# The rows of tiles 2 and 3 loaded on ScalarE's queue, the gate weights second on SyncE's queue

## What was changed

The load of the rows of tiles 2 and 3 (128 KB, one transfer) moves from the second place of SyncE's queue to ScalarE's queue, behind that of tile 1 and ahead of the load of the activation table. The gate weights thereby become second on SyncE's queue, and each load behind them moves up by one. No order of compute steps and no wait is changed.

```diff
@@ -340,7 +340,6 @@
         @block.sync
         def _(sp):
             sp.dma_start(x_rows[:, 0, :], x[0:P, :]).then_inc(landed["x0"], 16)
-            sp.dma_start(x_rows[:, 2:4, :], x[2 * P:4 * P, :].rearrange("(i p) d -> p i d", p=P)).then_inc(landed["x2"], 16)
             sp.dma_start(wg_i[:, :], wg).then_inc(landed["wg"], 16)
             sp.dma_start(wu_i[:, :], wu).then_inc(landed["wu"], 16)
             sp.dma_start(wd_i[:, :], wd).then_inc(landed["wd"], 16)
@@ -568,6 +567,7 @@
             once = Once(act)
             activate, copy = nc.scalar.activation, nc.scalar.copy
             act.dma_start(x_rows[:, 1, :], x[P:2 * P, :]).then_inc(landed["x1"], 16)
+            act.dma_start(x_rows[:, 2:4, :], x[2 * P:4 * P, :].rearrange("(i p) d -> p i d", p=P)).then_inc(landed["x2"], 16)
             nc.scalar.preload_act_table_set("silu_and_others")
 
             def gate_weights(_):
```

## What the kernel has to compute

```python
x = x + 0.5 * ffn(layernorm(x), w_gate, w_up, w_down)
x = x + attn(layernorm(x), Wq, bq, Wk, bk, Wv, bv, ln_g, ln_b, Wo, bo)
x = x + 0.5 * ffn(layernorm(x), w_gate, w_up, w_down)

def ffn(x, w_gate, w_up, w_down):      # int32 weights of 384 x 128, each times 1/127
    gate = einsum('bsd,hd->bsh', x, wg); up = einsum('bsd,hd->bsh', x, wu)
    return einsum('bsh,dh->bsd', silu(gate) * up, wd)

def attn(...):                         # 16 query heads, 4 key/value heads, head size 8, causal,
    ...                                # softmax, then layernorm of the output, ln_g, ln_b, @ Wo + bo
```

## The kernel as it stood

| | us |
|---|---|
| median of 3 runs | 59.53 (59.49 to 59.67) |
| the profiled execution, its own time | 60.15 |
| its span on core 0, the slowest | 58.4 (the eight cores: 57.2 to 58.4) |
| busy: PE, PEld, DVE, ACT, POOL | 52.5, 39.8, 46.7, 38.3, 23.0 |
| chain that ended last: PE, ACT, DMA, DVE | 67%, 10%, 9%, 5% of the span |
| granted TensorE clock, all cores | 1.000 |

### Its profile

How to read it: one execution, slowest core, us unless ns; L and a number is a source line. 1 busy time by engine, 2 the same in 40 slices (tenths; PEclk the granted TensorE clock), 3 DMA queues, 4 the chain that set the end, 5 groups by cost and what they waited for, 6 DMA issues and landing times.

```text
span 58.4 us, 2031 instructions; the slowest of 8 cores (57.2 to 58.4 us)
## 1 busy us (share of the span) xinstructions
PE 52.5 (90%) x827; PEld 39.8 (68%) x827; DVE 46.7 (80%) x135; ACT 38.3 (66%) x83; POOL 23.0 (39%) x57
## 2 busy tenths in 40 slices
PE   1997779999999999999999999999999999679940
PEld 1995579989886766286556455767669946578920
DVE  3356938999889999999999999895666539999930
ACT  1701399136778998998967969979999664504200
POOL 1929890088998949408100000003433901230000
PEclk9999999999999999999999999999999999999999
DMA  0696810000000000000000000000000000001031
GB/s 0 150 116 193 250 40 0 11 0 6 0 0 0 11 0 0 11 0 0 11 0 0 0 11 0 0 0 11 0 0 0 11 0 0 0 0 45 0 89 45
DMA packets 2217, 1.48 MB, mean 25 GB/s; under 512 B 496, under 2 KB 2208, under 8 KB 2208
## 3 DMA queue, kind: packets, MB, share of 16 engines
q1 hardware_dynamic: 1776, 1.16, 8.4%
q10 hardware_dynamic: 432, 0.20, 1.2%
HBM read 1.09 MB, written 0.26 MB: 23 GB/s over the span
## 4 chain that ended last, share of the span: by engine, by line
PE 67%; ACT 10%; DMA 9%; DVE 5%; issue 1%; SPq 1%; POOL 1%
PE banks L370 62%; DMA wg_i<-words 9%; ACT probs L640 4%; PE banks L402 3%; ACT L651 2%; PE banks L552 2%; ACT q_shifted L635 2%; ACT v_diag L627 1%; POOL inner_rstd L878 1%; DVE back_hu L741 1%; ACT wg_s L575 1%; DVE triples L708 1%; ACT q_rows L618 1%; SPq L343 1%; SPq L342 1%
## 5 line engine op out<-in xcount | busy, mean ns | idle before, releaser
L640 ACT ACTIVATE probs<-banks 128x1024 f32<-128x1024 f32 (+1 forms) x20 | 18.1, 953 | 2.5 <-PE banks L370 2.4
L766 DVE TENSOR_REDUCE m_part<-banks 128x4 f16<-128x1024 f32 (+7 forms) x16 | 15.2, 986 | 0.3 <-PE banks L370 0.2
L370 PE MATMUL banks<-probs,v_diag 128*32 128x128 f32 x288 | 9.7, 276 | 0.0
L878 POOL TENSOR_TENSOR ln_rstd<-ln_mv,neg_half 128x1 f32<-128x1 f32 x12 | 6.5, 552 | 6.9 <-DVE ln_mv L713 6.8
L878 POOL TENSOR_TENSOR inner_rstd<-inner_mv,neg_half 128x1 f32<-128x1 f32 x4 | 2.2, 555 | 16.8 <-DVE inner_mv L713 16.8
L370 PEld LDWEIGHTS banks<-probs,v_diag 128*32 128x32 f32 x288 | 7.3, 109 | 1.7 <-issue 1.2
L370 PE MATMUL banks<-k_diag,q_rows 64*128 64x512 f16 (+7 forms) x48 | 7.2, 321 | 0.0
L370 PE MATMUL banks<-q_shifted,k_diag 64*128 64x256 f16 x72 | 6.9, 273 | 0.1
L370 PE MATMUL banks<-warm_zeros 128*128 128x128 f16 x45 | 4.6, 292 | 1.2 <-DVE warm_zeros L663 1.2
L766 DVE TENSOR_REDUCE m_stat<-banks 128x4 f16<-128x128 f32 (+7 forms) x8 | 5.6, 749 | 0.2 <-PE banks L370 0.2
L591 ACT CAST ln_high<-banks 128x128 f16<-128x128 f32 x8 | 1.9, 266 | 5.1 <-PE banks L402 5.1
(11 more groups left out here) (117 smaller groups left out, 120.7 us busy)
## 6 DMA issues: line engine op xcount, KB each, us to landing
wg_i<-words SPq DMA_DIRECT2D x1, 192.0 KB, 5.4
wu_i<-words SPq DMA_DIRECT2D x1, 192.0 KB, 5.4
wd_i<-words SPq DMA_DIRECT2D x1, 192.0 KB, 5.5
x_rows<-words SPq DMA_DIRECT2D x1, 128.0 KB, 4.1
out<-y SPq DMA_DIRECT2D x2, 64.0 KB, 1.5
out<-y ACTq DMA_DIRECT2D x2, 64.0 KB, 1.6
bias_f<-words SPq DMA_DIRECT2D x1, 72.0 KB, 4.3
x_rows<-words SPq DMA_DIRECT2D x1, 64.0 KB, 2.8
```

The costliest lines, as they stand in the source:

```text
L370: return mm(ps, w, x, start=start, stop=True, skip_group_check=True)
L640: return activate(probs[w][:, e, :, 0:n, :].rearrange("p a n c -> p a (n c)"), banks("logits", w, e)[:, :, 0:2 * ROWS * n], ACT.Exp)
L766: return v.tensor_reduce(o, banks("scores", t, c)[:, :, 0:WIDE * (z - a)].rearrange("p a (u b k) -> p a b u k", b=IN_PAIR, k=KB), AX.XY, A ...
L878: return g_.tensor_tensor(ln[name]["rstd"][:, i:i + 1], ln[name]["mv"][:, i, 1:2], neg_half[:, :], ALU.pow)
```

## Timing with the edit

Change in run time: +1.1%.

| | before | changed |
|---|---|---|
| median, first comparison, us | 59.58 (59.49 to 59.67) | 60.39 (60.11 to 61.86) |
| ratio, with its 95% interval | | 1.0108 (1.0078 to 1.0138) |
| ratio in two later comparisons, on other occasions | | 1.0378 (1.0342 to 1.0414), 1.0351 (1.0313 to 1.0389) |

The change makes the kernel slower, by 1.1% in the first comparison and by 3.5 to 3.8% in the two later ones. The profile shown here is of an execution of 61.86 us, in which three cores ended late; the three other executions took 60.11 to 60.6 us, with no core above 58.9 us. The first ratio rests on those three and leaves 61.86 us out as a slow execution, while all ten executions of the later comparisons had a core that ended at 59.9 us or later, so the first ratio and the later ones do not measure the same mix.

The account below looks back on a forecast made before the run. The loads were taken to bound the start, through the gate weights. Rows 0.6 us later would free ScalarE at 7.4 us, against a conversion start of 7.13: 59.53 + 0.28 = 59.8 us, range 59.2 to 60.5.

Parts of the forecast that it names:

- The direction: At the start, rows of tiles 2 and 3 lose their turn ahead of the gate weights; slower, chance 0.52.
- The share of the DMA engines: On the busy DMA engines, rows and gate weights share equally, letting up to 128 KB of weights go between the rows.
- The size of the delay, +0.6 us: Rows of tiles 2 and 3 land an estimated 0.6 us later, at about 6.0 us, at some 200 GB/s.
- The starting point: Before the change, VectorE waits for rows at 5.38 us; ScalarE waits 0.32 us for gate weights, the most to gain.
- A shift of the first product reaches the end: A shift at 7.7 us, where TensorE follows nearly without a gap, reaches the end for the most part.
- ScalarE's second issue costs nothing: On ScalarE's queue the second issue is free: its table load ends at 2.51 us, three microseconds before its next work.
- the 0.32 us taken off: ScalarE's wait for the gate weights before their conversion, counted as the most that their earlier issue can give: 0.32 us.

## Afterwards

### Why the kernel became slower, and where the prediction held and missed

The main cause is that packets of weights now go ahead of the 128 KB of rows of tiles 2 and 3, for which VectorE, and behind it the first products, wait. Before the change no packet of weights was done before the middle packet of these rows, on any core; after it 109 to 165 were. By their last packet 343 KB of weights had been moved instead of 97 KB (medians of the cores). The rows' statistics start 0.95 us later (4.72 to 5.67 us) and the first product of the FFN 0.81 us later (6.79 to 7.60). This was tried from both sides. With the rows left on ScalarE's queue and only the weights issued 0.47 us later, behind a 4.5 KB load, the statistics started at 4.78 us, and five of ten executions took 1.0009 times the time before (0.9988 to 1.0029); the other five were 1.5 us or more longer. With these rows back on SyncE's queue and only the gate weights placed ahead of them, the statistics started at 5.37 to 5.76 us on every core and the kernel took 1.0276 times the time before (1.0238 to 1.0313). So the lateness comes with the order of the loads and needs no second queue. That the second queue costs nothing of its own is not shown, because of the five longer executions.

A second loss rides on the first. TensorE waits up to 2.0 us for the late rows in front of its second transpose, and on some cores it then runs the first FFN at half pace, which costs 1 to 1.5 us more. Two cores of one execution had their first product at 7.79 and 7.78 us; the one at full pace ended at 58.5 us, the one at half pace at 60.0. The time is that of the slowest core, so one such core is enough. Eight matmuls on zeros put into that wait brought the changed kernel from 1.0351 to 1.0128 times the kernel before, in the same series, and no core of six executions ended above 59.1 us, where each of the changed kernel's six had one at 59.9 us or later.

So the changed kernel has two prices: about 0.7 us for the late rows (60.1 to 60.6 us, three of four executions of the first comparison) and about 1.5 us more where a core runs at half pace (61.65 to 62.66 us, the fourth one and all ten of the later comparisons). Those three of the first comparison were not traced: that no core of theirs ran at half pace is read from their spans, 58.9 us at most.

The forecast was +0.28 us, 59.8 us in all. Step by step:

- *The direction.* Right: the rows of tiles 2 and 3 lose their turn ahead of the weights, VectorE's list puts their statistics ahead of the normalization of tile 1, and so all of the start is held back. The chain that ended last now runs through exactly these steps.
- *The share of the DMA engines.* The prediction let the rows share equally with the weights, so that up to 128 KB of weights would go between them. That the two loads meet on the same engines is right. The Trainium skill ("DMA: Bandwidth & Descriptors", section "Issuing engines are not separate DMA queues") says that DMAs run on the same 16 DMA engines and interleave, whichever engine started them; the packet records agree, since on every core packets of weights are done both before the rows' middle packet and between it and their last. But the share was not equal: 164 to 248 KB of weights were done by the time half of the rows' 128 KB was.
- *The size of the delay, +0.6 us.* Too small for that reason: 246 KB more of weights than before went ahead of the rows' last packet, not up to 128 KB, and the statistics start 0.95 us later (medians of the cores).
- *The starting point.* This step failed. The sum took core 0 of the trace before for the kernel: rows at 5.38 us and a wait of 0.32 us for the gate weights, so that 0.32 us could be won back. It was the slowest core of an execution of 60.15 us. On the other seven cores the rows came at 4.33 to 4.92 us, the conversion of the gate weights started at 5.86 to 6.42 us and never waited for its load, so on them there was nothing to win back.
- *A shift of the first product reaches the end.* Right on the cores at full pace: from there to the end of the span they take 50.7 to 50.9 us in the changed kernel, as before (50.7 to 51.1).
- *The half pace of TensorE.* Missing from the sum. It is why the later comparisons lie at 61.9 us, outside the range of 59.2 to 60.5 that held the first (60.39).
- *ScalarE's second issue costs nothing.* Right: the table load then runs from 1.72 to 3.00 us (core 3), and ScalarE's next work starts no earlier than 4.9 us on any core.

That the first comparison fell into the range was in part luck. The loss that its ratio gives, 0.64 us (1.08% of 59.58), is more than twice the 0.28 us forecast, and three of its four executions were without the half pace, which all later ones had. Without the 0.32 us taken off, the prediction's 0.6 us would have met the 0.64, but with a delay that was too small for the typical core.

What stays open is why TensorE runs at half pace on one core and not on another after a like wait, and why three executions were spared it and ten were not. The traces show two ways into it. Of the eight half-pace cores in the three traces of the changed kernel, five had not reached full pace before the wait and stayed at half; on one of them the products were 0.107 us apart until 9.8 us and 0.055 us from then on. Three had reached it (first transpose in 0.28 us) and fell back, after waits of 1.59 to 2.03 us.

### What to carry to other kernels

Order loads by who waits first over all queues together: a large load on another queue, issued at the same time, can go ahead of the smaller one that the first products need, and moving an issue forward by 0.47 us can cost more than it gives. Read all cores of the trace before a wait is counted as a gain; the slowest core of one execution may show a wait that the others don't have. And where TensorE is kept busy on zeros until the first data land, data that land 1 us later can leave it at half pace in the real products too. When several executions of a variant are much longer than the rest, tell both groups: the variant with the weights 0.47 us later matched the kernel before in five executions of ten and missed it in the others.

### What the runs showed of the hardware

- TensorE's pace after a wait is not settled by the length of the wait alone. Eight of 24 core traces of the changed kernel ran the products at half pace until 9.7 us or later, after waits of 0.79 to 2.03 us in front of the second transpose; others waited up to 1.21 us and ran at full pace. With eight matmuls on zeros in the wait, none of eight cores did.
- Matmuls of 128 columns were spaced 0.107 us at half pace and 0.055 us at full pace. The Trainium skill ("TensorE: Matmul & The Clock Gate", section "Wait — 56ns, not 53.3ns?") gives 106.7 and 55.6 ns for the two levels; the traces agree.
- The granted clock in the records can miss it: on the five cores that had not reached full pace before the wait its mean reads 1.000, on two of them while eight matmuls took 1.06 instead of 0.61 us in the first trace, and on the three that fell back it reads 0.972. Durations of equal matmuls are the surer sign.
